# The last graph attention layer and the q, k, v projection in one loop

### Which function is being tuned?

```python
h = jnp.maximum(_layernorm(x, axis=-1), 0.0)
x = x + gat_layers(h)                       # three layers; x is called x2 from here on
h = jnp.maximum(_layernorm(x, axis=-1), 0.0)
q = (h @ Wq.T + bq).reshape(N, HEAD_DIM, HEADS) * scaling
k = (h @ Wk.T + bk).reshape(N, HEAD_DIM, HEADS)
v = (h @ Wv.T + bv).reshape(N, HEAD_DIM, HEADS)
...
s = jnp.einsum('edh,edh->eh', q[row], k[col])
...
```

```python
h = (x @ W).reshape(N_NODES, HEADS, HEAD_DIM)
...
a = ex / s[dst]
msg = h[src] * a[:, :, None]
out = jax.ops.segment_sum(msg, dst, num_segments=N_NODES)
```

### Which lines change?

One loop now does both stages. Each step does the GAT work of a block that is 11 ahead (`LEAD`) and the projection of the present one. x2 stays in SBUF for the projection and is still stored to DRAM for the last stage. VectorE does the scale and shift (`normalise`), and ACT's copy of the turned block applies the relu. The sums of the GAT part have two PSUM banks where they had four; the turned block, q, and k with v have one bank each where they had four, two and two.

```diff
-SUMS = 4
-
-
-def last_gat_layer(nc, k, graph, table_in, x, x_out):
+SUMS = 2
+LEAD = 11
+HALVES = ((0, 4), (4, BATCH))
+
+
+def last_gat_and_qkv(nc, k, graph, table_in, x, x_out, w_qkv, b_qkv, q_table, kv_table):
...
+        p_hidden, p_q, p_kv = (s.ps(n, [P, 512]) for n in ("p_hidden", "p_q", "p_kv"))
...
+        def beside(gat, a, b, after):
+
+            to, c = divmod(b + LEAD, BATCH)
+            if after >= to:
+                gat(a.plus(to), c, after - to)
+
+        def lead(gat):
+            for n in range(LEAD):
+                gat(Batch(0, n // BATCH), n % BATCH, 2 * RG)
...
+            def statistics(a, b):
                 n, _ = a.n(b)
-                dve.wait_ge(own_weighed, n + 1)
-                dve.tensor_tensor(x_rows[:, a.s, b, :], sums(a, b)[:, 0:F], rows[:, a.s, b, 1, 0:F],
-                                  ALU.add).then_inc(averaged, 1)
+                dve.wait_ge(averaged, n + (AHEAD + 1))
+                dve.bn_stats(stats[:, b, :], x_rows[:, a.s, b, :]).then_inc(stats_ready, 1)
...
+            def normalise(a, b):
+                n, _ = a.n(b)
+                if b == 0:
+                    dve.wait_ge(scaled, a.i + 1)
+
+                dve.wait_ge(hid_turned, n)
+                dve.tensor_scalar(hidden[:, (a.h * BATCH + b) % RG, :], x_rows[:, a.s, b, :], rstd[:, a.q, b:b + 1],
+                                  move[:, a.q, b:b + 1], ALU.mult, ALU.add).then_inc(hid, 1)
+
+            def take_q(a, b):
+                n, _ = a.n(b)
+                g = half(b)
+                if b == HALVES[g][0]:
+                    dve.wait_ge(qkv_stored[g], a.i * 32)
+                dve.wait_ge(q_multiplied, n + 1)
+                dve.tensor_tensor(q_out[:, g, b - HALVES[g][0], 0:F], p_q[:, 0:F], bias[:, 0:F], ALU.add).then_inc(q_taken, 1)
+
+            def take_kv(a, b):
+                n, _ = a.n(b)
+                g = half(b)
+                dve.wait_ge(kv_multiplied, n + RG)
+                dve.tensor_tensor(kv_out[:, g, b - HALVES[g][0], :], p_kv[:, 0:2 * F], bias[:, F:3 * F], ALU.add).then_inc(kv_taken, 1)
+
+            def multiply_own(a, b):
+                n, _ = a.n(b)
+                g = half(b)
+                dve.wait_ge(q_taken, n + 2)
+                dve.wait_ge(kv_taken, n + 2)
+                dve.tensor_tensor(own[:], q_out[:, g, b - HALVES[g][0], 0:F], kv_out[:, g, b - HALVES[g][0], 0:F],
+                                  ALU.mult).then_inc(own_product, 1)
+
+            def sum_own(a, b):
+                n, _ = a.n(b)
+                g = half(b)
+                dve.wait_ge(own_product, n + 1)
+                dve.tensor_reduce(q_out[:, g, b - HALVES[g][0], F:QROW], own[:].rearrange("p (h d) -> p h d", h=HEADS),
+                                  axis=AX.X, op=ALU.add).then_inc(own_summed, 1)
...
+            def gat(a, b, after):
+                if b == 0 and after >= 1:
+                    soft.add_own(dve, a.plus(1))
+                if b == 2 and after >= 1:
+                    soft.invert(dve, a.plus(1))
+                if b == 3 and after >= 2:
+                    add_logits(a.plus(2))
+                if b == 5 and after >= 2:
+                    soft.scan_forward(dve, a.plus(2))
+                if b == 6 and after >= 2:
+                    soft.lower(dve, a.plus(2))
+                ahead(weigh, a, b, 4, after)
+                if b == 0 and after >= 1:
+                    soft.sum_forward(dve, a.plus(1))
+                if b == 2 and after >= 1:
+                    soft.weights(dve, a.plus(1))
+                if b == 3 and after >= 2:
+                    leak_logits(a.plus(2))
+                if b == 5 and after >= 2:
+                    soft.scan_back(dve, a.plus(2))
+                if b == 1 and after >= RG:
+                    make_place(a.plus(RG))
+                if b == 0 and after >= 1:
+                    soft.sum_back(dve, a.plus(1))
+                if b == 2 and after >= 1:
+                    soft.own_less_one(dve, a.plus(1), rows[:, a.plus(1).s, :, 0, F:ROW])
+                if b == 3 and after >= 2:
+                    soft.mask_own(dve, a.plus(2), soft.trio[:, a.q, 1, :], logits, a.i + 3)
+                ahead(weigh_own, a, b, 2, after)
+                if b == 3 and after >= 2:
+                    soft.take_larger(dve, a.plus(2), logits, a.i + 3)
+                if b == 4 and after >= 3:
+                    hot.make(dve, a.plus(3))
+                ahead(average, a, b, 2, after)
+                statistics(a, b)
+                if b == BATCH - 1:
+                    variance(a)
...
+                    take_q(a, b)
+                    beside(gat, a, b, after)
+                    if b == 3 and after >= 1:
+                        scale(a.plus(1))
+                    ahead(normalise, a, b, 3, after)
+                    take_kv(a, b)
+                    multiply_own(a, b)
+                    sum_own(a, b)
+
+            over(dve, start, batch)
...
             def add_up(a, b):
-                n, _ = a.n(b)
+                n, q = a.n(b)
                 pe.wait_ge(messages, n + 1)
 
                 pe.wait_ge(averaged, n + (AHEAD + 1 - SUMS))
-                nc.tensor.matmul(sums(a, b)[:, 0:ROW], hot.rows[:, a.s, b, :], rows[:, a.s, b, 0, :],
+                nc.tensor.matmul(p_sum[q][:, 0:ROW], hot.rows[:, a.s, b, :], rows[:, a.s, b, 0, :],
                                  start=True, stop=False, skip_group_check=True)
                 if b == 0:
                     pe.wait_ge(x_loaded[a.s], (a.round + 1) * 32)
-                nc.tensor.matmul(sums(a, b)[:, 0:F], k.ident[:], x_rows[:, a.s, b, :],
+                nc.tensor.matmul(p_sum[q][:, 0:F], k.ident[:], x_rows[:, a.s, b, :],
                                  start=False, stop=False, skip_group_check=True)
-                nc.tensor.matmul(sums(a, b)[:, 0:F], k.ones_b[0:3, :], k.b2_parts[:],
+                nc.tensor.matmul(p_sum[q][:, 0:F], k.ones_b[0:3, :], k.b2_parts[:],
                                  start=False, stop=True, skip_group_check=True).then_inc(summed, 1)
...
+            def turn_hidden(a, b):
+                n, _ = a.n(b)
+                pe.wait_ge(hid, n + (1 + (RG - 1) * BATCH))
+
+                pe.wait_ge(hid_copied, n)
+                for c in range(2):
+                    last = nc.tensor.transpose(p_hidden[:, c * P:(c + 1) * P], hidden[:, (a.h * BATCH + b) % RG, c * P:(c + 1) * P],
+                                               k.ident[:])
+                last.then_inc(hid_turned, 1)
+
+            def multiply(a, b):
+                n, _ = a.n(b)
+                pe.wait_ge(hid_copied, n + 1)
+                pe.wait_ge(q_taken, n + 1)
+                for c in range(2):
+                    last = nc.tensor.matmul(p_q[:, 0:F], hidden_t[:, (a.h * BATCH + b) % RG, c, :], w[:, c, 0:F],
+                                            start=(c == 0), stop=(c == 1))
+                last.then_inc(q_multiplied, 1)
+                pe.wait_ge(kv_taken, n + 1)
+                for c in range(2):
+                    last = nc.tensor.matmul(p_kv[:, 0:2 * F], hidden_t[:, (a.h * BATCH + b) % RG, c, :], w[:, c, F:3 * F],
+                                            start=(c == 0), stop=(c == 1))
+                last.then_inc(kv_multiplied, 1)
...
+            def gat(a, b, after):
+                ahead(add_up, a, b, 3, after)
+                if b == 4 and after >= 2:
+                    soft.turn(pe, a.plus(2))
+                if b == 0 and after >= 2:
+                    hot.turn(pe, a.plus(2), 0)
+                if b == 1 and after >= 2:
+                    spread_er(a.plus(2), 0)
+                    hot.turn(pe, a.plus(2), 1)
+                if b == 2 and after >= 2:
+                    spread_er(a.plus(2), 1)
+                if b == 1 and after >= 1:
+                    soft.turn_back(pe, a.plus(1))
...
+                    ahead(turn_hidden, a, b, 1, after)
+                    beside(gat, a, b, after)
+                    multiply(a, b)
+
...
+            def copy_hidden(a, b):
+                n, _ = a.n(b)
+                act.wait_ge(hid_turned, n + RG)
+
+                act.wait_ge(kv_multiplied, n)
+                nc.scalar.activation(hidden_t[:, (a.h * BATCH + b) % RG].rearrange("p c n -> p (c n)"), p_hidden[:, 0:F],
+                                     ACT.Relu).then_inc(hid_copied, 1)
...
+                    ahead(copy_hidden, a, b, 1, after)
+                    beside(gat, a, b, after)
...
-            last_gat_layer(nc, k, by_dst, tables[0], x, x2)
+            last_gat_and_qkv(nc, k, by_dst, tables[0], x, x2, w_qkv, b_qkv, q_table, kv_table)
+            dot_layer(nc, k, by_src, q_table, kv_table, x2, out)
...
-        with ExitStack() as late:
-            k.w_qkv = late.enter_context(nc.sbuf_tensor("w_qkv", [P, 2, 3 * F], F32))
-            k.b_qkv_row = late.enter_context(nc.sbuf_tensor("b_qkv_row", [P, 3 * F], F32))
-            load_qkv(nc, k, w_qkv, b_qkv)
```

(125 more changed lines are left out.)

43 lines of the change are left out of this document (26 added, 17 removed).

### What does the profiler show before the change?

One profiled execution on the slowest core, in us unless ns is written; L12 is line 12 of the kernel. 1 busy time (PEld: TensorE's weight loads), 2 busy tenths in 40 slices (PEclk: granted clock), 3 DMA queues, 4 the chain that ended last, 5 costly groups with the idle time before them and its releaser, 6 DMA issues. The chain is left out here.

```text
span 5457.6 us, 108793 instructions
## 1 busy us (share of the span) xinstructions
PE 5041.5 (92%) x24194; PEld 3588.1 (66%) x24194; DVE 4698.7 (86%) x14482; ACT 1975.4 (36%) x6836; POOL 1695.5 (31%) x1610
## 2 busy tenths in 40 slices
PE   4999799999899999989999979999999889999999
PEld 3777577777677777756666645555555557666666
DVE  7998699999899999968888867777777679999998
ACT  2565355555455555521111122222222222222222
POOL 0001444444254444445555400000000044344432
PEclk9999799999999999989999989999999989999999
DMA  4666455555445555457777745555555477777775
GB/s 133 208 220 202 128 158 157 158 157 158 134 145 158 157 157 158 154 166 241 241 241 241 226 152 182 172 181 174 178 177 176 157 245 250 247 247 251 251 249 181
DMA packets 927321, 1032.64 MB, mean 189 GB/s; under 512 B 77432, under 2 KB 844320, under 8 KB 927144
## 3 DMA queue, kind: packets, MB, share of 16 engines
q1 hardware_dynamic: 838376, 897.74, 50.7%
q0 software_dynamic: 88768, 133.02, 8.2%
HBM read 743.14 MB, written 418.35 MB: 213 GB/s over the span
## 5 line engine op out<-in xcount | busy, mean ns | idle before, releaser
L1085 POOL DMA_INDIRECT kept_rows<-table,gat_place x784 | 812.7, 1037 | 935.7 <-DVE gat_mean L1167 633.8
L1887 PE MATMUL qkv_product<-w_qkv,qkv_hidden_t 128*128 128x256 f32 (+1 forms) x3136 | 1081.1, 488 | 0.0
L1956 POOL DMA_INDIRECT kept_rows<-kv_table,dot_place x392 | 426.0, 1087 | 1846.7 <-DVE dot_place L2028 1255.0
L1282 PE MATMUL gat_p_next<-kept_w_gat,gat_mean_t 128*128 128x280 f32 x3136 | 881.6, 404 | 0.0
L1887 PEld LDWEIGHTS qkv_product<-w_qkv,qkv_hidden_t 128*128 128x128 f32 x3136 | 565.9, 190 | 232.0 <-issue 188.4
L1282 PEld LDWEIGHTS gat_p_next<-kept_w_gat,gat_mean_t 128*128 128x128 f32 x3136 | 577.8, 190 | 151.1 <-DVE gat_mean_t L1174 41.1
L1778 DVE TENSOR_TENSOR qkv_rows<-qkv_product,b_qkv_row 128x256 f32<-128x256 f32 (+1 forms) x784 | 399.9, 552 | 274.8 <-PE qkv_product L1887 272.0
L1421 POOL DMA_INDIRECT kept_rows<-table,gat_place x392 | 427.2, 1090 | 379.2 <-DVE gat_x_rows L1507 175.0
L1264 PE MATMUL gat_p_sum<-kept_rows,gat_onehot 128*128 128x264 f32 x1568 | 504.7, 404 | 20.0 <-DVE kept_rows L1151 3.1
L1347 ACT COPY gat_out_rows<-gat_p_next 128x264 f32<-128x264 f32 x784 | 296.5, 378 | 606.0 <-PE gat_p_next L1282 606.0
L1338 ACT ACTIVATE gat_mean_t<-gat_p_mean,kept_b_col 128x128 f32<-128x128 f32 x1568 | 494.3, 371 | 52.0 <-PE gat_p_mean L1273 45.5
(11 more groups left out here) (258 smaller groups left out, 9537.6 us busy)
## 6 DMA issues: line engine op xcount, KB each, us to landing
kept_rows<-table SPq DMA_DIRECT2D x168, 896.0 KB, 5.3
table<-gat_out_rows SPq DMA_DIRECT2D x112, 924.0 KB, 4.3
kv_table<-qkv_rows SPq DMA_DIRECT2D x56, 1792.0 KB, 9.4
table<-order_rows_out SPq DMA_DIRECT2D x56, 924.0 KB, 4.3
q_table<-qkv_rows SPq DMA_DIRECT2D x56, 924.0 KB, 4.3
dot_q_rows<-q_table SPq DMA_DIRECT2D x56, 924.0 KB, 9.0
x<-gat_x_rows SPq DMA_DIRECT2D x56, 896.0 KB, 5.0
dot_own_v<-kv_table SPq DMA_DIRECT2D x56, 896.0 KB, 9.8
```

The lines of the kernel that those rows point to most:

```text
L1085: pool.indirect_dma_start(rows[:, a.s, b, 0, :], None, table_in, bass.IndirectOffsetOnAxis(place[:, a.s, b:b + 1], 0), bounds_check=N - 1, ...
L1282: last = nc.tensor.matmul(p_next[q][:, 0:WCOLS], mean_t[:, ring(a, b), c, :], k.w_gat[:, layer + 1, c, :], start=(c == 0), stop=(c == 1))
L1887: last = nc.tensor.matmul(product[m][out][:, 0:cols], hidden_t[:, r, c, :], w[:, c, :], start=(c == 0), stop=(c == 1))
L1956: pool.indirect_dma_start(rows[:, a.s, b, 0:KV], None, kv_table, bass.IndirectOffsetOnAxis(place[:, a.s, b:b + 1], 0), bounds_check=N - 1, ...
```

### What were the times without the change?

| | |
|---|---|
| time, median of 3 runs | 5459.01 us (5457.28 to 5460.0) |
| the profiled execution | 5459.3 us, span 5457.6 us |
| granted TensorE clock, mean | 0.975 |
| PE busy | 5041.5 us (92%) |
| DVE busy | 4698.7 us (86%) |
| ACT busy | 1975.4 us (36%) |
| POOL busy | 1695.5 us (31%) |

### Did it help?

New time over old: 1.0352, so slower.

The changed kernel takes 5648.50 us (median of 4 runs, 5644.43 to 5663.08) against 5458.84 us before (4 runs, 5457.28 to 5460.0): ratio 1.0352, interval 1.0333 to 1.0372. The side was the likelier one of the prediction; the size was not: 24 us more were predicted, 190 came, outside the range.

The account below looks back on a forecast made before the run. A closed loop between VectorE and TensorE was taken to bound the fused step at 5.1 us: 2000 us over 392 blocks plus 85 filling, 2085, 24 more than the two stages; forecast 5480 us, range 5370 to 5560.

Parts of the forecast that it names:

- The side: Whole kernel: slower than before, chance 0.53, against 0.35 for faster and 0.12 for within 0.2%.
- The mechanism: Fused stage: VectorE's taking q and TensorE's sum wait for each other in a closed loop, 5.1 us a step.
- The rivals: Fused stage, from the follow-ups: VectorE's throughput, 157 us; ACT's table loads, up to 143 us; no chances given.
- The length of the loop: Fused stage, one step round VectorE and TensorE: 5.1 us, times 392 blocks 2000 us.
- the q product: TensorE's part of the loop in the fused stage: at most 0.95 us, a third of 2.84.
- hand-overs: Two passages between VectorE and TensorE in each fused step: about 0.25 us together, estimated.
- the filling: Fused stage outside its steady steps: some 85 us, from 125 less the passage between stages, about 30 to 40.
- The strongest other way: Fused stage: the loop has slack and TensorE sets the step, 1800 + 85 us, kernel about 5285; faster had chance 0.35.
- the free step: Fused stage with engines not held by the loop: TensorE's 4.6 us sets the step.

### Why the prediction had the side right and the size wrong

The measured outcome is 5648.5 us against 5458.8, 190 us slower (ratio 1.035), where the prediction was 5480 us, from a sum that made the two stages together 24 us longer.

**The mechanism held, and it is the main cause.** The prediction was that VectorE, which begins each step with taking q, and TensorE, whose next sum needs the average that VectorE makes after that, close a loop, so that neither engine can run ahead. Taking q behind the step's GAT work, and nothing else, brought the time from 5648.5 to 5474.5 us, 174 of the 190 us. The fused stage fell from 2134.0 to 1950.6 us, 49 us less than the two separate stages' 1999.3. In the steady part VectorE's waiting for q fell from 243.0 us in 302 waits to 23.7 in 18, TensorE's waiting for the average from 172.0 us to 59.8. Within its own stage the fusion was worth 49 us; the order of its step cost 183.

**The rivals fell.** If VectorE's added work were what counts, giving the scale and shift back to ACT should have brought about 157 us, 0.40 per block; it brought 33 in that stage and 44 in all, and left an undisturbed batch of 7 steps nearly as it was (35.9 against 36.1 us). If ACT's switching between its root and its exponential were what counts, taking the root out should have helped. It removed 107 table loads, 137 us of ACT's time, and the kernel took 5654.1 us.

**The length of the loop was nearly right.** Estimated were 5.1 us per step from taking q (0.42), VectorE's and TensorE's GAT work (1.72 and 1.77), the q product (0.95) and hand-overs (0.25). An undisturbed batch of 7 steps takes 36.1 us, 5.16 per step. Two terms were off and cancelled, so the near hit is partly luck: the q product measures 1.13 us, and not all GAT work stands in the loop (4.38 us round it in a step with only one operation of the work that comes once a batch). Over 52 batches of 7 the 0.06 us is about 21 us of the miss.

**The step that failed was the filling, the only term in the sum for everything that is not a steady step.** The prediction put 85 us on it, read off the two separate stages. Reckoned in the same way, the whole stage less 392 undisturbed steps of 5.16 us, it came to about 173 us. Taken from VectorE's first operation in the stage on, the fused stage was 111 us over its predicted length, 2134 us against 2023 (2085 less the 62 us that lie before that operation):

- 71 us are disturbances, which the sum had no term for: the mean batch takes 37.46 us where an undisturbed one takes 36.1, times 52. At the end of each turn of four batches VectorE stops for about 3.1 us with no other engine to wait for (34.3 us in all); in the two separate stages no such stop was longer than 0.3 us. TensorE waits for its average, its granted clock is then 0.62 instead of 1.00, and the next q takes 2.08 us instead of 1.13. In 12 of 52 batches, away from the turn ends, q was as slow in the fourth step, which then took 7.9 to 8.3 us instead of 6.8; why the clock falls there stays open, since the waits ahead of it are no longer than in the other batches. These disturbances don't hang on the loop between the engines: with q taken later they cost as much, 1.38 us a batch against 1.36. With the scale and shift on ACT, which leaves VectorE less to do, they cost 0.87, and no fourth step was slow.
- 21 us are the 0.06 us per step, and the other 19 us lie in the lead of 11 blocks (the first q is taken 75 us after the stage begins) and in the end of the stage.

**The unnamed assumption that failed was that the last stage stays as it is.** Its source is the same, and it went from 1090.7 to 1144.7 us, 54 of the 190. In both kernels VectorE stops at the end of each of its loop's 12 turns, 3.0 us on average, with no engine to wait for; in the changed one it stops a second time, 1.8 us, a few operations later. The granted clock of the stage fell from 0.97 to 0.94, and TensorE, with the same 5040 instructions, was busy for 29 us more. With extra instructions ahead of the loop the second stop went away (64 of them) or moved two operations later and shrank (252 of them), and the stage took 1132 us in both. So 13 us of the 54 went with nothing but instructions put ahead of the loop; two kernels with the same VectorE program differed by 3.5 us. Over all eight kernels measured the stage is longer where VectorE's stops per turn are longer, nearly in order:

| kernel | stops per turn, us | last stage, us |
|---|---|---|
| before | 3.0 | 1090.7 |
| before, 4 instructions more | 3.2 | 1097.9 |
| changed, 64 instructions more | 3.8 | 1132.1 |
| changed, 252 instructions more | 4.0 | 1131.5 |
| changed, scale and shift on ACT | 4.1 | 1137.0 |
| changed | 4.8 | 1144.7 |
| changed, ACT's root left out | 4.9 | 1148.2 |
| changed, q taken later | 6.5 | 1162.7 |

The stops themselves grew by only 12 times 1.8, 21 us, and VectorE's waiting for TensorE's product in front of its last operation on a block by 19 us, from 16.6 to 35.6. That this comes through TensorE's lower clock behind each stop fits the clock and the busy time, but no run isolated it. Why fusing two stages lengthened the stops of a third stays open beyond those 13 us, and so does what sets the length of the first stop. The profile names no engine that VectorE waits for at this stop, and it stands where the loop jumps back. This fits a rule of the Trainium skill ("Runtime: NRT & Kernel Launch", section "Instruction fetch mechanics"): instructions are fetched ahead in order, in blocks of 256, and a taken branch out of the two blocks at hand forces a fetch before the engine goes on. The trace agrees in this, that with the code moved by 4 instructions, modulo 256, the second stop moved by two operations the other way; a length for the stop that page doesn't give. It agrees too in that the loops of 240 and 244 VectorE instructions a turn, in the stages before the change, had no stop over 0.3 us, and those of 388, 389 and 573 had one. Against it stands that with 64 more instructions the loop of 389 begins 8 into a block in the built program and so lies within two blocks, and the first stop remained, 3.8 us.

The sum: 24 us predicted, 111 more in the fused stage, 54 in the last one, less 4 us of an earlier start: 185, the difference of the two profiled spans. Put by cause: the order of the step cost the fused stage 183 us, the fusion gave it 49, and the last stage took 54.

**The strongest other way** in the prediction was a loop with slack, in which TensorE's work sets the step at 4.6 us, and 5285 us in all. With q taken later the step is 4.66 us, so the free step was sized well. Even then the kernel took 5474.5 us: a mean batch of 33.98 us instead of 32.6, and a last stage of 1162.7 us. With the last stage at its old 1090.7 it would have been about 5402 (worked out, not run).

### What carries over to other kernels?

When two pipelined stages are fused, go round one step of the merged order and look for a result that an engine takes first thing while the other engine's next input is made behind it; take such a result last, and the same instructions run free of the loop (here 5.16 to 4.66 us per step). Where a loop of two engines does remain, no engine's busy share shows it. Price it by its length and add every stop of either engine, with the slower TensorE clock behind it; a merged loop can bring stops that neither stage had (here 34 us), whatever the order of the step. A change in one stage can move the time of an untouched one, so compare all stages and not only the one that was edited.

### What of the hardware was not expected

- VectorE stops for 3.0 to 4.2 us on average at the end of each loop turn in the last stage (388 or 389 VectorE instructions a turn in the built programs), and for 3.1 us in the fused stage (573). In the third layer and the projection before (240 and 244) no such stop was longer than 0.3 us. A second stop of 0.9 to 2.3 us can follow within the first operations of the next turn, and its place shifts with the code ahead of it.
- In the fused stage the granted clock was 1.00 before a 3 us stop and 0.62 in the 3.7 us behind it, and the q product there took 2.08 us instead of 1.13. The same slow q came in 12 of 52 batches away from the stops (granted clock 0.57 in one of them), behind waits no longer than in the batches where q took 1.13 us.
- 107 activation table loads of 1.28 us cost this kernel nothing that shows: without them it took 5654.1 us, with them 5648.5.
